# A four-layer graph network on one core: x turned pair by pair in the prologue, another order of ELU, softmax and aggregations in layers 0 and 2

### Which function is being tuned?

```python
x = layernorm(x + L0(x))   # GAT: 8 heads x 768, ELU, then GAT with 1 head
x = layernorm(x + L1(x))   # GCN, 768 x 768
x = layernorm(x + L2(x))   # GAT with loops: 4 heads x 512, ELU, then 1 head
x = layernorm(x + L3(x))   # GAT, 12 heads x 64, residual, relu

def gat_layer(x, W, a_s, a_d, b, src, dst):
    h = (x @ W).reshape(n, H, C)
    e = leaky_relu(sum(h * a_s, -1)[src] + sum(h * a_d, -1)[dst], 0.2)
    e = exp(e - segment_max(e, dst)[dst])
    alpha = e / (segment_sum(e, dst)[dst] + 1e-16)
    return segment_sum(h[src] * alpha[:, :, None], dst) + b

h = elu(gat_layer(x, W1, ...))        # heads side by side
out = gat_layer(h, W2, ...)           # one head
```

### What was edited?

- Prologue, TensorE: 16 matmuls of zeros as soon as the zeros are there; 7 count chunks; then x is turned by pairs of blocks (`turn_pair`), with 4 chunks after each of the first two pairs. 15 chunks instead of 21 stand ahead of the first product, 19 instead of 13 between its blocks. The single warming matmul ahead of the product and its wait go.
- Prologue, ScalarE and VectorE: the steps of the later chunks stand between the weight blocks, and the low parts of x pairs 1 and 2 follow blocks 1 and 3 instead of 0 and 2.
- Layer 0, TensorE: for the last turn of the loop (head 6) the aggregation stands ahead of the last three blocks of `product_z` of head 5.
- Layer 2: softmax is cut in a part up to the maximum (`softmax_max`) and the rest (`head_count`), with other work between them; the halves of weights, ELU parts and copies stand in another order on ScalarE and VectorE; on TensorE the turnings, spreads and aggregations move, head 2's aggregation from behind head 1's `product_z` to ahead of it. The load of the attention vectors moves by one half.

The work of the layers is the same; new are the 16 small matmuls.

```diff
-    EARLY, LEAD, PER_BLOCK = 11, 21, 4
-    stepped = [c for c in range(EC) if (c % 3 < 2 if c < LEAD else c >= LEAD + PER_BLOCK)]
+    EARLY, BETWEEN, PER_BLOCK = 7, 4, 4
+    LEAD = EARLY + 2 * BETWEEN
+    behind = [range(LEAD + PER_BLOCK * k, min(LEAD + PER_BLOCK * (k + 1), EC)) for k in range(KD)]
+    stepped = [c for c in range(LEAD) if c % 3 < 2]
+    for k, steps_here in enumerate((2, 3, 3, 3)):
+        stepped.extend(behind[k][:steps_here])
...
@@ scalar, prologue
             high_block(0)
+            steps(c for c in stepped if c in behind[0])
             high_block(1)
             xt_high(0, 1, heads_ps)
             high_block(2)
+            steps(c for c in stepped if c in behind[1])
             high_block(3)
             xt_high(0, 2, heads_ps)
+            steps(c for c in stepped if c in behind[2])
             high_block(4)
+            steps(c for c in stepped if c in behind[3])
             high_block(5)
-            steps(c for c in stepped if c >= LEAD)
@@ scalar, layer 2 (u: the third head's first half)
             copy_h(L2, 1, 0)
+            high_half(u)
             copy_h(L2, 0, 1)
-            high_half(u)
             high_half(u + 1)
+            high_half(u + 2)
+            exps(H0 + 1)
             copy_h(L2, 1, 1)
-            exps(H0 + 1)
-            high_half(u + 2)
             copy_attention(H0 + 1)
             elu(L2, 0)
+            high_half(u + 3)
+            exps(H0 + 2)
             copy_h(L2, 2, 0)
-            exps(H0 + 2)
-            high_half(u + 3)
+            high_half(u + 4)
             copy_h(L2, 2, 1)
+            high_half(u + 5)
             copy_attention(H0 + 2)
-            high_half(u + 4)
+            high_half(u + 6)
             exps(H0 + 3)
-            high_half(u + 5)
             elu(L2, 1)
+            high_half(u + 7)
+            copy_h(L2, 3, 0)
             copy_attention(H0 + 3)
...
@@ vector, prologue
-                if k % 2 == 0 and k < 2 * (XP - 1):
-                    xt_low(0, k // 2 + 1, heads_ps)
+                if k in (1, 3):
+                    xt_low(0, (k + 1) // 2, heads_ps)
@@ vector, layer 2
             scores(H0 + 1, C2, 0)
+            low_half(u)
             scores(H0 + 1, C2, 1)
-            low_half(u)
+            dve.wait_ge(absent_ready, 2)
+            softmax_max(H0 + 1, looped)
             low_half(u + 1)
-            dve.wait_ge(absent_ready, 2)
-            head_softmax(L2, 0, looped)
+            head_count(L2, 0, looped)
             scores(H0 + 2, C2, 0)
             scores(H0 + 2, C2, 1)
+            softmax_max(H0 + 2, looped)
             low_half(u + 2)
             elu_sum(L2, 0, 0)
             elu_sum(L2, 0, 1)
-            head_softmax(L2, 1, looped)
             z_low(L2, 0, 0)
             z_low(L2, 0, 1)
             low_half(u + 3)
+            head_count(L2, 1, looped)
             scores(H0 + 3, C2, 0)
             scores(H0 + 3, C2, 1)
             low_half(u + 4)
-            head_softmax(L2, 2, looped)
+            softmax_max(H0 + 3, looped)
             low_half(u + 5)
-            add_bias(2)
+            head_count(L2, 2, looped)
             elu(L2, 1)
             low_half(u + 6)
             scores(H0 + 4, C2, 0)
             low_half(u + 7)
             scores(H0 + 4, C2, 1)
+            add_bias(2)
             low_half(u + 8)
-            head_softmax(L2, 3, looped)
+            elu_sum(L2, 2, 0)
+            softmax_max(H0 + 4, looped)
+            elu_sum(L2, 2, 1)
+            head_count(L2, 3, looped)
+            z_low(L2, 2, 0)
             low_half(u + 9)
-            elu(L2, 2)
+            z_low(L2, 2, 1)
@@ tensor, prologue (turn_x goes)
+            def turn_pair(p):
+                for k in (2 * p, 2 * p + 1):
+                    for t in range(T):
+                        ins = pe.transpose(pair_ps(heads_ps, p)[:, k % 2, t * P:(t + 1) * P],
+                                           x_nat[:, t, k * P:(k + 1) * P], ident[:, :])
+                ins.then_inc(xt_turned, 1)
+            pe.wait_ge(zeros_ready, 1)
+            for n in range(WARM_START):
+                o = 3 * BANK + n % 4 * P
+                pe.matmul(heads_ps[:, o:o + P], zeros[:, :], zeros[:, :], start=True, stop=True)
             for c in range(EARLY):
                 count_chunk(c)
             pe.wait_ge(consts_ready, 1)
-            turn_x(x_landed, [16] * T, heads_ps)
-            for c in range(EARLY, LEAD):
-                count_chunk(c)
-            pe.wait_ge(xt_hi_ready, 1)
-            keep_warm(heads_ps[:, 3 * BANK:4 * BANK], 1)
+            pe.wait_ge(x_landed, 16)
+            for p in range(XP):
+                turn_pair(p)
+                if p < XP - 1:
+                    for c in range(EARLY + BETWEEN * p, EARLY + BETWEEN * (p + 1)):
+                        count_chunk(c)
@@ tensor, layer 0
                 spread_scores(i + 1)
-                product_z(L0, i - 1, range(KU, KD))
-                aggregate(L0, i)
+                if i < H0 - 2:
+                    product_z(L0, i - 1, range(KU, KD))
+                    aggregate(L0, i)
+                else:
+                    aggregate(L0, i)
+                    product_z(L0, i - 1, range(KU, KD))
                 turn_attention(L0, i + 1)
@@ tensor, layer 2
                 if (t, k) == (0, KD - 2):
                     turn_attention(L2, 0)
-                if (t, k) == (0, KD - 1):
+                if (t, k) == (1, 0):
                     aggregate(L2, 0)
+                if (t, k) == (1, 1):
                     spread_scores(H0 + 2)
             product_z(L2, 0, range(2))
             turn_attention(L2, 1)
+            product_z(L2, 0, range(2, 4))
             spread_scores(H0 + 3)
-            product_z(L2, 0, range(2, 4))
             aggregate(L2, 1)
-            turn_attention(L2, 2)
-            multiply(product_h(L2, 3, tiles_first()))
-            product_z(L2, 1, range(2))
+            for t, k in product_h(L2, 3, tiles_first()):
+                if (t, k) == (1, 0):
+                    turn_attention(L2, 2)
+            aggregate(L2, 2)
             spread_scores(H0 + 4)
-            product_z(L2, 1, range(2, 4))
-            aggregate(L2, 2)
+            product_z(L2, 1, range(3))
             turn_attention(L2, 3)
+            product_z(L2, 1, range(3, 4))
             product_z(L2, 2, range(2))
             aggregate(L2, 3)
```

More of the change, by code:

```diff
@@ L200, in gnn_kernel @@
         misc_ps = ctx.enter_context(nc.psum_tensor("misc_ps", [P, BANK], F32))
-        WARM_SCORES, WARM_SOFTMAX, WARM_NORM = 8, 13, 10
+        WARM_START, WARM_SCORES, WARM_SOFTMAX, WARM_NORM = 16, 8, 13, 10
         x_landed = sem("x_landed")
@@ L219, in gnn_kernel @@
         consts_ready = sem("consts_ready")
+        zeros_ready = sem("zeros_ready")
         iota_ready = sem("iota_ready")
@@ L447, in _ @@
             load_half(u + 6)
+            load_half(u + 7)
             load_vectors(H0 + 3, l2_as1, l2_ad1, 2)
-            load_half(u + 7)
             load_half(u + 8)
+            load_half(u + 9)
             load_vectors(H0 + 4, l2_as1, l2_ad1, 3)
-            load_half(u + 9)
             load_half(u + 10)
@@ L662, in _ @@
             copy_h(L2, 1, 0)
+            high_half(u)
             copy_h(L2, 0, 1)
-            high_half(u)
             high_half(u + 1)
+            high_half(u + 2)
+            exps(H0 + 1)
             copy_h(L2, 1, 1)
-            exps(H0 + 1)
-            high_half(u + 2)
             copy_attention(H0 + 1)
             elu(L2, 0)
+            high_half(u + 3)
+            exps(H0 + 2)
             copy_h(L2, 2, 0)
-            exps(H0 + 2)
-            high_half(u + 3)
+            high_half(u + 4)
             copy_h(L2, 2, 1)
+            high_half(u + 5)
             copy_attention(H0 + 2)
-            high_half(u + 4)
+            high_half(u + 6)
             exps(H0 + 3)
-            high_half(u + 5)
             elu(L2, 1)
+            high_half(u + 7)
+            copy_h(L2, 3, 0)
             copy_attention(H0 + 3)
-            high_half(u + 6)
-            copy_h(L2, 3, 0)
-            high_half(u + 7)
+            high_half(u + 8)
             copy_h(L2, 3, 1)
-            high_half(u + 8)
+            high_half(u + 9)
+            elu_relus(L2, 2, 0)
+            elu_exponential(L2, 2, 0)
+            elu_relus(L2, 2, 1)
+            elu_exponential(L2, 2, 1)
             exps(H0 + 4)
-            high_half(u + 9)
-            elu(L2, 2)
+            z_high(L2, 2, 0)
+            high_half(u + 10)
             copy_attention(H0 + 4)
-            high_half(u + 10)
+            z_high(L2, 2, 1)
             high_half(u + 11)
@@ L733, in _ @@
             pool.iota(iota_i[:, :], pattern=[[1, N]], base=0, channel_multiplier=0).then_inc(iota_ready, 1)
+            pool.memset(zeros[:, :].bitcast(F32), 0.0).then_inc(zeros_ready, 1)
             pool.memset(ident[:, :], 0.0).then_inc(consts_zeroed, 1)
@@ L737, in _ @@
```

(29 more changed lines are left out.)

### What did one profiled run look like?

How to read it: one execution, slowest core, us unless ns; L and a number is a source line. 1 busy time by engine, 2 the same in 40 slices (tenths; PEclk the granted TensorE clock), 3 DMA queues, 4 the chain that set the end, 5 groups by cost and what they waited for, 6 DMA issues and landing times.

```text
span 460.0 us, 6370 instructions
## 1 busy us (share of the span) xinstructions
PE 433.7 (94%) x2436; PEld 371.8 (81%) x2436; DVE 316.8 (69%) x674; ACT 249.3 (54%) x374; POOL 11.1 (2%) x30
## 2 busy tenths in 40 slices
PE   6899999999999999999998999999989989999972
PEld 5788888888888888888887886878768878869962
DVE  5978797875685776867656465774888855453885
ACT  6955874646656637446567412233566574215930
POOL 1000000000000000000000001020000000010001
PEclk9999999999999999999999999999999999999985
DMA  8986758377265273571762042344637510000001
GB/s 296 308 299 201 245 199 282 104 252 229 88 210 183 103 275 103 170 262 59 234 215 68 1 151 55 114 133 144 207 105 248 153 65 0 2 1 1 1 1 68
DMA packets 25279, 67.13 MB, mean 146 GB/s; under 512 B 2145, under 2 KB 2209, under 8 KB 25249
## 3 DMA queue, kind: packets, MB, share of 16 engines
q1 hardware_dynamic: 25104, 66.71, 44.1%
q10 hardware_dynamic: 144, 0.02, 0.0%
HBM read 65.94 MB, written 0.79 MB: 145 GB/s over the span
## 4 chain that ended last, share of the span: by engine, by line
PE 80%; DVE 10%; ACT 5%; issue 2%; POOL 1%; DMA 0%; POOLq 0%; DVEq 0%; ACTq 0%
PE acc_ps L1257 23%; PE heads_ps L1229 23%; PE heads_ps L1326 12%; PE acc_ps L1281 4%; PE acc_ps L1229 2%; PE heads_ps L1380 2%; PE misc_ps L1354 2%; DVE w_lo L776 2%; DVE product L808 1%; PE misc_ps L1288 1%; PE heads_ps L1361 1%; PE misc_ps L1306 1%; PE acc_ps L1456 1%; PE heads_ps L1547 1%; PE heads_ps L1569 1%
## 5 line engine op out<-in xcount | busy, mean ns | idle before, releaser
L776 DVE TENSOR_TENSOR w_lo<-w_raw,w_hi 128x2304 fp32r<-128x2304 f32 (+1 forms) x48 | 109.4, 2289 | 28.4 <-ACT w_hi L494 28.1
L494 ACT ACTIVATE w_hi<-w_raw 128x2304 fp32r<-128x2304 f32 (+1 forms) x48 | 91.1, 1907 | 14.1 <-PE heads_ps L1229 11.5
L1229 PE MATMUL heads_ps<-w_hi,xt_hi 128*128 128x512 f32 x216 | 63.1, 355 | 0.0
L1229 PE MATMUL heads_ps<-w_hi,xt_lo 128*128 128x512 f32 x216 | 62.7, 353 | 0.0
L1229 PE MATMUL heads_ps<-w_lo,xt_hi 128*128 128x512 f32 x216 | 61.8, 349 | 0.0
L1326 PE MATMUL heads_ps<-at,homes 128*128 128x256 f32 x256 | 57.3, 379 | 0.0
L1326 PEld LDWEIGHTS heads_ps<-at,homes 128*128 128x128 f32 x256 | 48.5, 190 | 6.9 <-ACT at L537 0.4
L808 DVE CUSTOM_DVE_ANT_0 product<-homes 128x768 bf16<-128x768 f32 (+1 forms) x52 | 43.1, 872 | 13.7 <-ACT homes L586 6.9
L845 DVE SCALAR_TENSOR_TENSOR z<-heads_ps,bias_one,z 128x256 f32<-128x256 f32 x64 | 27.9, 480 | 35.6 <-ACT z L553 35.6
L1257 PE MATMUL acc_ps<-w_hi,z_hi 128*128 128x512 f32 x216 | 47.6, 342 | 1.8 <-ACT z_hi L561 1.8
L1257 PE MATMUL acc_ps<-w_hi,z_lo 128*128 128x512 f32 x216 | 46.6, 338 | 2.4 <-DVE z_lo L852 2.4
(11 more groups left out here) (182 smaller groups left out, 573.4 us busy)
## 6 DMA issues: line engine op xcount, KB each, us to landing
w_raw<-in_L_gnn_W SPq DMA_DIRECT2D x32, 1152.0 KB, 5.8
w_raw<-in_L_gnn_W SPq DMA_DIRECT2D x16, 768.0 KB, 4.4
homes<-in_L_gnn_a_src SPq DMA_DIRECT2D x9, 384.0 KB, 5.1
homes<-in_L_gnn_a_dst SPq DMA_DIRECT2D x9, 384.0 KB, 7.2
w_raw<-in_L_gnn_W SPq DMA_DIRECT2D x6, 384.0 KB, 6.2
xb<-in_L_gnn_b SPq DMA_DIRECT2D x6, 384.0 KB, 5.0
homes<-in_L_gnn_att_src SPq DMA_DIRECT2D x4, 256.0 KB, 3.8
homes<-in_L_gnn_att_dst SPq DMA_DIRECT2D x4, 256.0 KB, 5.9
```

The lines of the kernel that those rows point to most:

```text
L494: act.activation(w_hi[:, u % SLOTS, 0:size], w_raw[:, u % RAWS, 0:size], ACT.Copy).then_inc(split_hi, 1)
L776: dve.tensor_tensor(w_lo[:, j, 0:size], w_raw[:, u % RAWS, 0:size], w_hi[:, j, 0:size].bitcast(F32), ALU.subtract).then_inc(split_lo, 1)
L1229: ins = pe.matmul(to[:, q:q + size], x_part[:, k, tile_k], w_part[:, o + q:o + q + size], start=opens and not (shared and t == 1 and n == ...
```

### What were the times without the change?

| | |
|---|---|
| time, median of 3 runs | 460.92 us (460.62 to 460.92) |
| profiled execution: its time | 461.83 us |
| profiled execution: its span | 460.0 us |
| TensorE matmul (PE) busy | 433.7 us, 94% |
| TensorE weight load (PEld) busy | 371.8 us, 81% |
| VectorE (DVE) busy | 316.8 us, 69% |
| ScalarE (ACT) busy | 249.3 us, 54% |
| GpSimd (POOL) busy | 11.1 us, 2% |
| DMA | 67.13 MB, mean 146 GB/s |

### What was predicted before the run?

The prediction took TensorE, busy for nearly all of the span, to bound the kernel where the change acts. Its terms summed as 460.9 - 2.1 - 1.1 - 0.8 = 456.9 us, range 454.9 to 458.9.

### Faster or slower?

| | before | after |
|---|---|---|
| time, median | 460.92 us (460.62 to 461.42, 4 runs) | 455.52 us (454.66 to 457.01, 4 runs) |
| profiled execution: its time, its span | 461.83, 460.0 us | 455.63, 453.8 us |
| TensorE busy | 433.7 us, 94% | 434.0 us, 96% |

The account below looks back on a forecast made before the run.

Parts of the forecast that it names:

- the sum of 4.0 us: Whole kernel: prologue -2.1 us, layer 0's tail -1.1 us and layer 2 -0.8 us, taken from 460.9 us.
- Prologue, forecast -2.1 us: Prologue: first product near 10.2 us, 3.5 us sooner, less 1.4 us for six chunks moved behind it; net -2.1 us.
- The first: that 16 matmuls on zeros: Prologue: 16 zero matmuls run while TensorE idles before 3.81 us and should raise its pace.
- The second: that ScalarE: Prologue: helpers are not the limit; ScalarE writes 8 steps in 3.49 us, and its 10 steps end near 8 us.
- The 2.2 us from there to the first product: Prologue: after ScalarE's steps, one copy of x, one weight block and VectorE's two subtractions take about 2.2 us.
- Six chunks more: Prologue: six count chunks move behind the first product and cost 12 x 0.12 = 1.4 us there.
- End of layer 0, forecast -1.1 us: Layer 0's tail: aggregation ahead of three product blocks (6.3 us) lets ELU finish under them; the 1.16 us wait goes.
- Layer 2, forecast -0.8 us: Layer 2: TensorE's old waits of 4.6 us go, new ones leave about 3.8 us; -0.8 us.
- The walk through the new order: Layer 2: old waits go and new ones come, for head 0's z, head 1's attention and head 3's.
- 1.5 us for head 0's z: Layer 2: VectorE holds in head 1's maximum until the spread after the aggregation, so head 0's z is about 1.5 us late.
- 1.4 us for head 1's attention: Layer 2: head 1's attention comes about 1.4 us late in the new order.
- 1.6 us for head 3's: Layer 2: head 3's attention comes about 1.6 us late in the new order.

### Why was the prediction right, and which of its terms were not?

The prediction was 456.9 us, range 454.9 to 458.9, faster at 0.91; measured 455.5 us. The main cause is what it said: TensorE bounds the kernel, and the change takes stops out of TensorE's stream. The stops listed at the end of layer 0 and in layer 2 fell from 5.8 us to 2.7 us, and these two stages are 4.1 us shorter; with the first product 2.06 us sooner, the span fell from 460.0 to 453.8 us. But the sum of 4.0 us came from three terms that were each off: the prologue was put 1.2 us too high, the other two together 2.2 us too low. That the total lies within 1.4 us of the measured time is in part luck.

**Prologue, forecast -2.1 us, measured about -0.9 us.** Two steps failed. The first: that 16 matmuls on zeros in TensorE's idle time at the start bring the quick pace to the edge counts behind them. They took 3.7 us where 2.4 us were idle, held the first count back from 3.8 to 4.85 us, and the counts behind them still took 0.23 us a matmul. With the zeros alone added to the old kernel the time did not change (ratio 0.9999, 0.9980 to 1.0019), and with 4 zeros instead of 16 the new kernel took 455.4 us against 455.5. The second: that ScalarE, which writes the steps for the counts, is not the limit and ends its 10 steps near 8 us. The 2.2 us from there to the first product were right (2.26 us), but the last step ended at 9.43 us, because it waits for TensorE to free one of six buffers, and TensorE was late and slow. So the product started at 11.69 us and not at 10.2. What gains is the order: 15 chunks instead of 21 stand ahead of the product and x is turned by pairs, so the last leading step waits for the count of chunk 7 instead of chunk 13 and ends 2.06 us sooner (9.43 us against 11.49), and the product starts 2.06 us sooner too. Six chunks more then stand behind it, forecast at 1.4 us; 0.8 us are left at the first aggregation. With the prologue's part alone on the old kernel the ratio was 0.9975 (0.9966 to 0.9985), 1.2 us.

**End of layer 0, forecast -1.1 us, measured -1.7 us.** The mechanism was right: with head 6's aggregation ahead of three blocks of product, its ELU is done when the next product wants it. Only the size was off. The wait was listed with 1.16 us, but between the two instructions that frame it 1.73 us went: 1.34 us at the wait itself, 0.11 us in slower matmuls behind it, and 0.29 us in a short stop ahead of it, for the high part of the same ELU, that the profile does not list. With this one aggregation moved on the old kernel the stage took the same time (231.95 us from the first aggregation to layer 0's output, 233.66 us before) and the ratio was 0.9943 (0.9929 to 0.9956); the 2.6 us of that ratio are more than the stage explains, and this was left open.

**Layer 2, forecast -0.8 us, measured -2.4 us, the largest part.** Before, TensorE stopped for 4.6 us in four listed places. The walk through the new order said that three new stops come, 1.5 us for head 0's z, 1.4 us for head 1's attention and 1.6 us for head 3's. These make 4.5 us, which would leave a gain of 0.1 us; why the sum went on with 3.8 us it does not say. The first came as said (1.7 us), the second smaller (1.0 us), the third not at all: head 3's attention was scaled at 369.1 us, just ahead of TensorE, which turned it at 369.57 us without a stop. So 2.7 us of stops are left and 1.9 us went. The other 0.5 us are what stops cost beside their listed idle time: an estimate from the distances between the starts around each stop, less what the same distances are without one, gives about 5.6 us before and 3.1 us after (the longest stop before, listed with 1.76 us, lies in a distance of 2.36 us that is 0.35 us without it). With layer 2's new orders alone on the old kernel the ratio was 0.9945 (0.9922 to 0.9968), and its stage took 122.82 us as in the whole change, against 125.23 us before.

**Why head 0's z is late** was shown too. VectorE, which works in order, was sent to head 1's maximum before its input could be there, idled 4.6 us, and only then took the weight half and the ELU sums that TensorE's product waited for. The page "TensorE: Matmul & The Clock Gate" of the Trainium skill (section "Architectural detail: the array is 16× 32×32, not 1× 128×128") calls ScalarE's and VectorE's queues strict FIFO. The trace agrees: the sum whose input was ready at 330.97 us started at 335.09 us, although VectorE did nothing until 332.33 us. With that one maximum moved behind the sums, both remaining stops of TensorE in layer 2 went, the stage became 3.05 us shorter, and the kernel took 452.3 us against 455.5.

**What the terms do not cover.** Behind layer 2 the two profiled executions differ by 1.25 us with the same code: TensorE's granted clock is 0.5 over its last matmuls before, and 0.79 and then 0.64 in the two stretches of 3 us after. In the eight kernels profiled that stretch took 54.1 to 55.7 us with no order that follows the changes, so it is spread, not gain. The three stages give 0.9 + 1.7 + 2.4 = 5.0 us, within the measured 5.3 us (4.0 to 6.5).

### What carries over to other kernels?

Before a long in-order program is given a new order, ask of each operation of the helping engines when its input can be there at the earliest; one that stands too early holds everything behind it, and moving a single maximum by three places was worth about 3 us here, more than half of what the whole change gained. A helper with few buffers is held by the engine that it feeds: look for the operation that frees the buffer of the last step ahead of the one you want to start sooner. The listed waits came out too small here (1.16 us where 1.73 us went): take the distance between the starts of two instructions that frame a stop. Measure a change with several parts by stages at fixed instructions; the two stages in the middle repeated to 0.3 us here, where the whole times of one kernel spread by 2 to 3.4 us.

### What did the runs show of the hardware that was not expected?

- For its first 7.5 to 10 us TensorE takes 0.22 to 0.23 us for a 128x256 bf16 matmul and then 0.12 to 0.13 us, while the granted clock is listed as 1.00 throughout. Where the quick pace comes differs between executions of the same code: the old prologue started its product at 13.75, 14.30 and 13.52 us. Sixteen zero matmuls from 1.37 us on did not bring it reliably: with the new prologue the counts behind them were slow until about 7.9 us in the changed kernel and until about 9.4 us in the one with the maximum moved, and with the zeros added alone until about 9 us.
- A 128x128 fp32r matmul on zeros took 0.23 us at that pace, as long as a 128x256 one in bf16.
- Near the end the granted clock falls to 0.5 in all eight kernels, during a wait of TensorE of 2.85 us or up to some 2 us behind it, and comes back at differing points or, in three of the eight, not before the last matmul: 54.1 to 55.7 us from layer 2's output to the end with the same code.
